# Cross-attention and gated feed-forward in one kernel: Q from a transposed x, with centred weights and the deviation applied at the eviction

## The chip, the cores and the metric

One Trainium2 chip, one of its cores. The metric is the device time of one execution, in microseconds (us). The kernel is one launch, and everything is float32 at the interface.

## What is computed

`x` and `ctx` are (8, 128, 512): eight batches of 128 rows. Attention has 16 heads, and every head has 4 interfering copies (m). All biases are present.

```
def proj(x, W, bias):
    y = (x @ W.T + bias).reshape(b, s, H, dk, M)
    return jnp.transpose(y, (0, 2, 1, 3, 4))
qh, kh, vh = proj(layernorm(x), Wq, bq), proj(ctx, Wk, bk), proj(ctx, Wv, bv)
interfere = lambda x: x + 0.1 * amp[0] * einsum('bhsdi,hij->bhsdj', x, interference)
scores  = einsum('bhqdm,bhkdm->bhqkm', interfere(qh), interfere(kh)) / sqrt(dk)
out     = einsum('bhqkm,bhkdm->bhqdm', softmax(scores, axis=3), interfere(vh))
x = x + out.reshape(b, s, dm) @ Wo.T + bo
x = x + (silu(layernorm(x) @ W_gate.T) * (layernorm(x) @ W_up.T)) @ W_down.T
layernorm(x) = (x - mean(x)) / sqrt(var(x) + eps)
```

## The kernel before

**Precision.** Products are made of three matmuls with a high and a low part of each operand (H x H, H x L, L x H). ScalarE makes the high part by a rounding copy, and VectorE subtracts it from the source to make the low part (`low`, L740). So each operand costs one instruction on each of the two engines.

**Steps.** The attention runs in 64 steps, 8 a batch, each for a pair of heads. In step g TensorE computes the scores of pair g (L980), VectorE reduces them to negated maxima (`mx`, L784, two instructions a step), and five steps later (LAGP) TensorE computes the same scores transposed with the maxima folded in (L989), ScalarE exponentiates them (L617), and TensorE multiplies by V (L1012). The maxima go through a transpose (`nm`, L1077), ScalarE's copy `nmT` and a GpSimd DMA into `Qst` (the job "shift"). TensorE's scores of step g+1 wait for the maxima of step g, which free the two PSUM banks.

**Jobs.** Everything else is a list of jobs, placed at steps by `plan()` (L100): OPERANDS, SECOND and THIRD say at which step, relative to a batch's first, its operands are made; the prologue is the two lists at steps -2 and -1. Each engine walks the steps and does its part of each job in that order, so a wait holds back everything behind it on that engine. `half` is the first six matmuls of a product of twelve, `proj` the rest or the whole. VectorE walks a step in its own order (VECTOR).

**Q before.** "norm" takes mean and variance of `x` (`moments`), GpSimd raises the variance to the power -1/2 (`rstd`), "xn" normalises `xin` in place (L831), "xT" transposes it by four TensorE transposes (L1069) into PSUM, ScalarE and VectorE split it into `xTH` and `xTL`. "proj" multiplies by the mixed Wq, and VectorE adds the bias at the eviction to `kq` (L837). "stack" transposes `kq` (L1074), splits it into `kqH` and `kqL`, which SyncE writes to `stack_scratch` in DRAM (L470). "stack_load" reads it back as `Qst` or `Kst` (L482), the operands of the scores. K goes the same way, from `ctx` (`cin`, `cH`, `cL`).

**Weights.** A job "W" multiplies a quarter of a weight by the interference matrix `BD` (L1046, four matmuls), and the engines split the result into `WH` and `WL`. Wo is loaded whole, split by ScalarE and GpSimd (L558), and "bias_dot" (L1063) multiplies V's bias by Wo; "bias_out" adds it to `bob`. In the prologue every job has a PSUM bank by its number, modulo 8 or 6, and waits for the job that had it before.

SyncE's queue carries nearly all loads in the order in which they are issued. `spare_rows(i)` (L420) fills the unused rows of one of two scratch buffers.

## Time and profile before

| | us |
|---|---|
| median of 3 runs | 426.7 |
| lowest, highest | 424.38, 427.95 |
| the profiled execution | 424.46 |
| its span, first to last instruction | 422.7 |
| granted TensorE clock, share of full | 1.00 |

The profile is of a single execution, and its span is what the trace's times count from. PE is TensorE's matmuls, PEld its weight loads, which overlap them; DVE is VectorE, ACT ScalarE, POOL GpSimd, SP SyncE. In a timeline the first number is the start, the second the length of a merged group, and what stands in brackets is the idle time ahead and its releaser. Matmuls are pipelined: the next starts before the last one's end, so starts tell the pace.

### The profile page before, as it was taken

How to read it: one execution, taken by the hardware profiler on the slowest of the kernel's cores; microseconds unless marked ns; L12 is line 12 of the kernel's file. 1: busy time of each engine (PE TensorE's matmuls, PEld its weight loads, DVE VectorE, ACT ScalarE, POOL GpSimd, SP SyncE). 2: the span in 40 equal slices, each digit the busy share in tenths (PEclk: the TensorE clock that was granted, in tenths of full speed). 3: DMA queues.
4: the chain of work that ended last, by engine and by line, in shares of the span. 5: the costliest groups of instructions: out<-in, count | busy, mean ns of one | idle time of the engine just before them, and what ended most of it. 6: DMA issues, size and time to landing. Idle time of an engine off the chain costs nothing. (4 is left out here: it accounts for less than half of the span.)

```text
span 422.7 us, 9125 instructions
## 1 busy us (share of the span) xinstructions
PE 406.5 (96%) x3612; PEld 317.4 (75%) x3612; DVE 259.5 (61%) x518; ACT 170.0 (40%) x374; POOL 56.8 (13%) x97
## 2 busy tenths in 40 slices
PE   8899899999999999998998999999999999999996
PEld 8786676777777777776676778688878888888875
DVE  3674778889898898878898557655422125122212
ACT  3541256656546555555755643443311111111110
POOL 2404222113122122212221100000000000000000
PEclk9999999999999999999999999999999999999999
DMA  9977776756766763769251262372110005000002
GB/s 227 370 233 262 220 254 199 247 159 199 246 202 233 217 214 106 228 234 311 96 159 44 79 172 76 111 239 56 62 40 0 2 0 199 2 0 0 2 0 99
DMA packets 61922, 61.25 MB, mean 145 GB/s; under 512 B 6600, under 2 KB 49608, under 8 KB 59816
## 3 DMA queue, kind: packets, MB, share of 16 engines
q1 hardware_dynamic: 58872, 60.11, 44.8%
q0 software_dynamic: 2048, 0.54, 0.6%
q8 instruction: 29, 0.48, 0.4%
q10 hardware_dynamic: 960, 0.02, 0.1%
q14 instruction: 13, 0.11, 0.1%
HBM read 41.11 MB, written 19.92 MB: 144 GB/s over the span
## 5 line engine op out<-in xcount | busy, mean ns | idle before, releaser
L617 ACT ACTIVATE PT<-PS 128x512 f32<-128x512 f32 x128 | 69.5, 595 | 72.0 <-PE PS L989 70.1
L784 DVE TENSOR_REDUCE mx<-PS 128x4 f32<-128x512 f32 x128 | 82.2, 684 | 14.8 <-PE PS L980 13.7
L574 POOL DMA_DIRECT2D Qst<-nmT x64 | 36.8, 579 | 150.8 <-ACT nmT L583 150.5
L980 PEld LDWEIGHTS PS<-Kst,Qst 24*128 24x128 f32 x512 | 33.3, 185 | 25.6 <-issue 19.3
L761 DVE SCALAR_TENSOR_TENSOR cin<-xin,PS 128x512 f32<-128x512 f32 (+1 forms) x22 | 15.1, 687 | 59.3 <-ACT xin L603 59.1
L980 PE MATMUL PS<-Kst,Qst 24*128 24x128 f32 x512 | 42.3, 283 | 2.4 <-DVE mx L784 1.1
L989 PE MATMUL PS<-Qst,Kst 26*128 26x128 f32 x512 | 42.3, 283 | 0.0
L603 ACT ACTIVATE xin<-PS 128x512 f32<-128x512 f32 (+1 forms) x22 | 13.1, 598 | 66.2 <-PE PS L912 64.2
L1012 PE MATMUL PS<-PT,Vpad 128*32 128x128 f32 x1024 | 37.9, 277 | 0.4 <-ACT reg L624 0.4
L912 PE MATMUL PS<-x2H,gH 128*128 128x512 f32 (+1 forms) x88 | 35.1, 399 | 1.4 <-DVE kq L769 1.1
L912 PE MATMUL PS<-x2H,uH 128*128 128x512 f32 (+1 forms) x88 | 34.9, 396 | 0.0
L989 PEld LDWEIGHTS PS<-Qst,Kst 26*128 26x128 f32 x512 | 33.3, 185 | 1.8 <-issue 1.8
L912 PE MATMUL PS<-x2H,gL 128*128 128x512 f32 (+1 forms) x88 | 34.4, 391 | 0.0
L912 PE MATMUL PS<-x2H,uL 128*128 128x512 f32 (+1 forms) x88 | 34.4, 390 | 0.0
L912 PE MATMUL PS<-x2L,gH 128*128 128x512 f32 (+1 forms) x88 | 34.3, 390 | 0.0
L912 PE MATMUL PS<-x2L,uH 128*128 128x512 f32 (+1 forms) x88 | 34.3, 390 | 0.0
L769 DVE SCALAR_TENSOR_TENSOR kq<-cin,PS 128x512 f32<-128x512 f32 (+1 forms) x22 | 15.1, 687 | 25.2 <-PE PS L912 24.9
L1012 PEld LDWEIGHTS PS<-PT,Vpad 128*32 128x32 f32 x1024 | 25.0, 109 | 4.3 <-ACT reg L624 0.7
L912 PE MATMUL PS<-WH,cH 128*128 128x512 f32 x64 | 27.7, 432 | 0.3 <-DVE cL L740 0.3
L912 PE MATMUL PS<-WH,cL 128*128 128x512 f32 x64 | 25.3, 395 | 0.0
L912 PE MATMUL PS<-WL,cH 128*128 128x512 f32 x64 | 25.1, 393 | 0.0
L912 PEld LDWEIGHTS PS<-x2H,gH 128*128 128x128 f32 (+1 forms) x88 | 16.3, 185 | 5.9 <-DVE kq L769 1.4
(125 smaller groups left out, 781.1 us busy)
## 6 DMA issues: line engine op xcount, KB each, us to landing
stack_scratch<-kqH SPq DMA_DIRECT2D x32, 256.0 KB, 2.9
Kst<-stack_scratch SPq DMA_DIRECT2D x8, 1024.0 KB, 5.3
Qst<-stack_scratch SPq DMA_DIRECT2D x8, 1024.0 KB, 4.8
stack_scratch<-kqL SPq DMA_DIRECT2D x16, 256.0 KB, 3.1
fin<-in_WgT_dram SPq DMA_DIRECT2D x10, 256.0 KB, 3.2
fin<-in_WuT_dram SPq DMA_DIRECT2D x10, 256.0 KB, 3.6
fin<-in_WdT_dram SPq DMA_DIRECT2D x10, 256.0 KB, 3.8
cin<-in_ctxT_dram SPq DMA_DIRECT2D x8, 256.0 KB, 5.1
```

The source lines that it names most:

```text
L574: pool.dma_start(Qst[slot(j[1])][RROWS + p:P:SLOT, u, :, :].bitcast(F32), nmT[q % 2][4 * M * p:4 * M * (p + 1), :].bitcast(F32)).then_inc( ...
L603: act.activation(th[0:mj, :], PS[0:mj, GUBANK[n][0], :], ACT.Tanh, scale=0.5).then_inc(th_ready, 1)
L617: act.activation(PT[e % PTN][:, k, :, :], PS[:, 2 + k, :].rearrange("p (c t) -> p c t", c=4), ACT.Exp, scale=DK ** -0.5).then_inc(exp_read ...
L761: dve.scalar_tensor_tensor(out=hu[0:mj, :], in0=th[0:mj, :], scalar=1.0, in1=PS[0:mj, GUBANK[n][0], :], op0=ALU.add, op1=ALU.mult).then_in ...
L769: dve.scalar_tensor_tensor(out=hf[0:mj, :], in0=hu[0:mj, :], scalar=0.5, in1=PS[0:mj, GUBANK[n][1], :], op0=ALU.mult, op1=ALU.mult).then_i ...
L784: dve.tensor_reduce(mx[:, 2 * i + k, :], PS[:, k, :].rearrange("p (m t) -> p m t", m=M), AX.X, ALU.max, negate=True).then_inc(max_ready, 1)
L912: last = pe.matmul(out_, lhs(l, i), rhs(r, i), start=(i == k == 0), stop=(i == n - 1 and k == 2))
L980: last = pe.matmul(PS[:, h, m * S:m * S + S], Q[SLOT * q:SLOT * q + RROWS, u, m, :], K[SLOT * q:SLOT * q + RROWS, u, m, :], start=True, st ...
L989: last = pe.matmul(PS[:, 2 + h, m * S:m * S + S], K[SLOT * q:SLOT * q + SROWS, u, m, :], Q[SLOT * q:SLOT * q + SROWS, u, m, :], start=True ...
L1012: last = pe.matmul(PS[32 * m:32 * m + 32, 4, 0:S], Vpad[b % 2][:, h, m, :], PT[v % PTN][:, h % 2, m, :], start=(h % PER == 0), stop=(h == ...
```

## The change

- The host also passes `xt`, x with its last two axes exchanged, and "xtin" loads it into a new tile `xc`. "xT" has no TensorE part any more: ScalarE and VectorE split `xc`. The job "xn" is gone. "norm" stays, for `rstd` alone, and `xin` is still loaded for it.
- The mean is taken out of Wq in place of x: the new job "centre" subtracts, for each of Wq's rows, its mean over the 512 inputs. VectorE sums four quarters, ScalarE adds the negative mean to three of four tiles, VectorE to the fourth. TensorE's "W" jobs of Wq wait for it.
- Q's eviction multiplies by `rstd` and adds the bias in one instruction.
- `product` waits for batch 0's weights quarter by quarter (`ready`), not for the last one.
- The prologue has batch 1's Q product and K1's stack in front of the first scores. Batch 0's V product is split over steps 0 and 1. Wo's split and "bias_dot" move to step 2, and its load ("Wo_load") behind the load of batch 0's Q stack. `Wn[3]` lies elsewhere in memory.
- A prologue job takes the PSUM bank that was used longest ago.

```
-OPERANDS = dict(norm=-10, xn=-8, xT=-6, xin=-5, half_q=-5, proj_q=-4, stack_q=-3, load_q=-1,
+OPERANDS = dict(norm=-10, xT=-6, xtin=-5, xin=-9, half_q=-5, proj_q=-4, stack_q=-3, load_q=-1,
                 split_ctx=-5, cin=-4, half_k=-1, proj_k=0, stack_k=1, load_k=3, half_v=5, proj_v=6)
 
-SECOND = dict(stack_k=0, load_k=2, half_q=0, proj_q=1, stack_q=2, load_q=4, half_v=5, proj_v=6)
-
-THIRD = dict(OPERANDS, norm=-8, xn=-7)
+SECOND = dict(stack_q=1, load_k=1, load_q=3, half_v=5, proj_v=6)
+
+THIRD = dict(OPERANDS, norm=-8, xin=-7)
...
-    for job in (*W(KW), ("split_ctx", 0), ("norm", 0), ("bias", KW), ("bias", QW), ("xn", 0), ("cin", 0), ("proj", KW, 0),
-                ("xT", 0), ("vpad",), ("xin", 0), *W(QW)[:1], ("stack", KW, 0), ("stack_load", KW, 0), *W(QW)[1:],
-                ("split_ctx", 1), ("norm", 1), ("proj", QW, 0), *W(VW)[:1], ("stack", QW, 0), ("stack_load", QW, 0)):
+    for job in (*W(KW), ("split_ctx", 0), ("bias", KW), ("bias", QW), ("cin", 0), ("centre",), ("proj", KW, 0), ("xT", 0), ("vpad",),
+                *W(QW)[:1], ("stack", KW, 0), ("xtin", 0), ("stack_load", KW, 0), *W(QW)[1:3], ("norm", 0), *W(QW)[3:], ("xin", 0),
+                ("split_ctx", 1), ("proj", QW, 0), *W(VW)[:1], ("stack", QW, 0), ("stack_load", QW, 0)):
         place(-2, *job)
-    for job in (("xn", 1), *W(VW)[1:2], ("bias", VW), *W(VW)[2:3], ("xT", 1), ("xin", 1), *W(VW)[3:], ("cin", 1),
-                ("biasT",), ("proj", KW, 1), ("Wo",), ("bias_dot",)):
+    for job in (("xT", 1), *W(VW)[1:2], ("bias", VW), ("norm", 1), *W(VW)[2:], ("xin", 1), ("xtin", 1), ("cin", 1), ("Wo_load",),
+                ("proj", KW, 1), ("half", QW, 1), ("biasT",), ("stack", KW, 1), ("proj", QW, 1)):
         place(-1, *job)
-    place(1, "bias_out")
-    place(2, "proj", VW, 0)
+    place(0, "half", VW, 0)
+    place(1, "proj", VW, 0)
+    place(2, "Wo")
+    place(2, "bias_dot")
+    place(3, "bias_out")
...
-        if n < alone:
-            BANK[j] = n % 8
+        if n < before:
+            free = range(0 if n < alone else 2, 8)
+            BANK[j] = min(free, key=lambda k: max((i for i in range(n) if BANK[banked[i]] == k), default=k - 8))
         elif j[0] == "bias_dot":
             BANK[j] = 3
-        elif n < before:
-            BANK[j] = 2 + n % 6
...
-                    sp.dma_start(xin[:, :], x[0]).then_inc(x_in, 16)
+            sp.dma_start(xc[:, :, :], columns(xt[0])).then_inc(xt_in, 16)
+            sp.dma_start(xin[:, :], x[0]).then_inc(x_in, 16)
             sp.dma_start(Wn[VW][:, :, :], columns(Wv)).then_inc(w_in[VW], 16)
-            sp.dma_start(Wn[3][:, :, :], columns(WoT)).then_inc(w_in[3], 16)
-            sp.dma_start(bob[:, :], bo).then_inc(bo_in, 16)
...
-                        multiplied(sp, "xT", b)
+                        sp.wait_ge(stat, 3 * b + 1)
                         sp.dma_start(xin[:, :], x[b + 1]).then_inc(x_in, 16)
+                    if j[0] == "xtin" and b + 1 < B:
+                        sp.wait_ge(low_x, b + 1)
+                        sp.dma_start(xc[:, :, :], columns(xt[b + 1])).then_inc(xt_in, 16)
...
+                    if j[0] == "Wo_load":
+                        sp.dma_start(Wn[3][:, :, :], columns(WoT)).then_inc(w_in[3], 16)
+                        sp.dma_start(bob[:, :], bo).then_inc(bo_in, 16)
+                        spare_rows(1)
...
-                            multiplied(sp, "bias_dot")
-                            sp.wait_ge(wo_low, 1)
+                            multiplied(sp, "W", VW, KB - 1)
...
+                        if b == 0:
+                            multiplied(sp, "bias_dot")
+                            sp.wait_ge(wo_low, 1)
...
-                        ended(act, "bias_out")
-                        act.wait_ge(wo_low, 1)
+                        multiplied(act, "biasT")
...
+                    if j[0] == "centre":
+                        act.wait_ge(summed, 2 + KB)
+                        for f in range(KB - 1):
+                            act.activation(Wn[QW][:, f, :], Wn[QW][:, f, :], ACT.Identity, bias=cen[:, f:f + 1]
+                                           ).then_inc(centred[0], 1)
...
-                        high(xTH[:, :, :], ps.rearrange("p (k t) -> p k t", k=KB))
+                        act.wait_ge(xt_in, 16 * (b + 1))
+                        if b:
+                            multiplied(act, "proj", QW, b - 1)
+                        high(xTH[:, :, :], xc[:, :, :])
...
+                        since(dve, rstd_ready, b)
                         moments(xin, x_in, 16 * (b + 1), stats, mv, ve, stat, b)
-                    if j[0] == "xn":
-
-                        dve.wait_ge(rstd_ready, b + 1)
-                        dve.tensor_scalar(xin[:, :], xin[:, :], mv[:, 0:1], rstd[:, 0:1],
-                                          ALU.subtract, ALU.mult).then_inc(xn_ready, 1)
+                    if j[0] == "centre":
+                        for k in range(KB):
+                            dve.wait_ge(wkq_in[QW][k], 16)
+                            dve.tensor_reduce(part[:, k, :], Wn[QW][:, :, k * P:k * P + P], AX.X, ALU.add, negate=True
+                                              ).then_inc(summed, 1)
+                        dve.wait_ge(summed, KB)
+                        dve.tensor_reduce(cen[:, :], part[:, :, :].rearrange("p k f -> p f k"), AX.X, ALU.add
+                                          ).then_inc(summed, 1)
+                        dve.wait_ge(summed, KB + 1)
+                        dve.tensor_scalar(cen[:, :], cen[:, :], 1.0 / D, None, ALU.mult).then_inc(summed, 1)
+                        dve.wait_ge(summed, KB + 2)
+                        dve.tensor_scalar(Wn[QW][:, KB - 1, :], Wn[QW][:, KB - 1, :], cen[:, KB - 1:KB], None, ALU.add
+                                          ).then_inc(centred[1], 1)
                     if j[0] == "proj" and j[1] != VW:
                         multiplied(dve, *j)
                         if b == 0:
                             ended(dve, "bias", j[1])
-                        dve.tensor_tensor(kq[:, :], ps, bias[j[1]][:, :], ALU.add).then_inc(dve_done, 1)
+                        if j[1] == KW:
+                            dve.tensor_tensor(kq[:, :], ps, bias[KW][:, :], ALU.add).then_inc(dve_done, 1)
+                        else:
+                            dve.wait_ge(rstd_ready, b + 1)
+                            dve.scalar_tensor_tensor(out=kq[:, :], in0=ps, scalar=rstd[b % 2][:, 0:1], in1=bias[QW][:, :],
+                                                     op0=ALU.mult, op1=ALU.add).then_inc(dve_done, 1)
...
-                        low(j, xTL[:, :, :], ps.rearrange("p (k t) -> p k t", k=KB), xTH[:, :, :]
-                            ).then_inc(dve_done, 1)
+                        low(j, xTL[:, :, :], xc[:, :, :], xTH[:, :, :]).then_inc(low_x, 1)
...
+                    if ready is not None:
+                        ended(pe, *ready, i)
...
-                if b == 0:
-                    ended(pe, "W", w, KB - 1)
                 if w == QW:
-                    ended(pe, "xT", b)
+                    pe.wait_ge(low_x, b + 1)
...
+                            if w == QW:
+                                pe.wait_ge(centred[f == KB - 1], 1 if f == KB - 1 else f + 1)
...
-                    if j[0] == "xT":
-                        pe.wait_ge(xn_ready, b + 1)
-                        for k in range(KB):
-                            last = pe.transpose(ps[:, k * S:k * S + S], xin[:, k * P:k * P + P], ident[:, :])
...
+        "xt": a["x"].transpose(0, 2, 1),
```

VectorE, the stretch of the prologue that ends with K0's stack; `part` and `cen` are the sums and negative means of Wq. Before:

```order
L740 TENSOR_TENSOR WL<-PS,WH 128x512 x4
L740 TENSOR_TENSOR cL<-cin,cH 128x512
L751 BN_STATS stats<-xin 128x6
L753 BN_AGGR mv<-stats 128x2
L755 TENSOR_SCALAR ve<-mv 128x1
L831 TENSOR_SCALAR xin<-xin,mv,rstd 128x512
L837 TENSOR_TENSOR kq<-PS,bias 128x512
L740 TENSOR_TENSOR xTL<-PS,xTH 128x512
L740 TENSOR_TENSOR WL<-PS,WH 128x512
L740 TENSOR_TENSOR kqL<-PS,kqH 128x512
```

After:

```order
L764 TENSOR_TENSOR WL<-PS,WH 128x512 x4
L764 TENSOR_TENSOR cL<-cin,cH 128x512
L856 TENSOR_REDUCE part<-Wn 128x4 x4
L859 TENSOR_REDUCE cen<-part 128x4
L862 TENSOR_SCALAR cen<-cen 128x4
L864 TENSOR_SCALAR Wn<-Wn,cen 128x512
L871 TENSOR_TENSOR kq<-PS,bias 128x512
L764 TENSOR_TENSOR xTL<-xc,xTH 128x512
L764 TENSOR_TENSOR WL<-PS,WH 128x512
L764 TENSOR_TENSOR kqL<-PS,kqH 128x512
```

The three small instructions and the normalisation ahead of `kq` have gone (the moments stand later), and seven instructions of centring stand there: four reductions, two small operations and an addition.

TensorE, from the last work ahead of step 0 to the scores of step 3. The eight-fold row with Kst is a step's scores; the rows with `xTH` are Q products, those with `cH` K or V products (three rows are a quarter, and what repeats is left out); `kq` rows are stack transposes; Wn,bvT is "bias_dot". Before:

```order
L1063 MATMUL PS<-Wn,bvT 128x512 x4
L980 MATMUL PS<-Kst,Qst 128x128 x8
L1074 MATMUL PS<-ident,kq 128x128 x4
L912 MATMUL PS<-WH,xTH 128x512
...
L980 MATMUL PS<-Kst,Qst 128x128 x8
L912 MATMUL PS<-WH,xTH 128x512
...
L980 MATMUL PS<-Kst,Qst 128x128 x8
L1077 MATMUL PS<-ident,nm 32x128
L1074 MATMUL PS<-ident,kq 128x128 x4
L1069 MATMUL PS<-ident,xin 128x128 x4
L912 MATMUL PS<-WH,cH 128x512
```

After:

```order
L1110 MATMUL PS<-ident,kq 128x128 x4
L951 MATMUL PS<-WH,xTH 128x512
...
L1018 MATMUL PS<-Kst,Qst 128x128 x8
L951 MATMUL PS<-WH,cH 128x512
...
L1018 MATMUL PS<-Kst,Qst 128x128 x8
L1110 MATMUL PS<-ident,kq 128x128 x4
L951 MATMUL PS<-WH,cH 128x512
...
L1018 MATMUL PS<-Kst,Qst 128x128 x8
L1113 MATMUL PS<-ident,nm 32x128
L1103 MATMUL PS<-Wn,bvT 128x512 x4
L1018 MATMUL PS<-Kst,Qst 128x128 x8
```

"bias_dot" stood ahead of step 0 and now stands behind step 2's `nm`; K1's `kq` transposes and batch 1's Q product moved ahead of step 0, and the transposes of `xin` are gone.

SyncE's queue, from the load of batch 0's Kst to batch 1's stack writes. Before:

```order
L482 DMA Kst<-stack_scratch 128x2048
L470 DMA stack_scratch<-kqH 128x4x128 x2
L470 DMA stack_scratch<-kqL 128x4x128
L482 DMA Qst<-stack_scratch 128x2048
L423 DMA stack_scratch<-Kst 4x2x2048
L428 DMA stack_scratch<-in_Wk_dram 16x4x768
L428 DMA stack_scratch<-in_Wk_dram 16x4x1024
L459 DMA xin<-in_x_dram 128x512
L456 DMA cin<-in_ctxT_dram 128x4x128
L470 DMA stack_scratch<-kqH 128x4x128 x2
```

After:

```order
L482 DMA stack_scratch<-kqL 128x4x128
L497 DMA Qst<-stack_scratch 128x2048
L468 DMA xin<-in_x_dram 128x512
L471 DMA xc<-in_xt_dram 128x4x128
L465 DMA cin<-in_ctxT_dram 128x4x128
L484 DMA Wn<-in_WoT_dram 128x4x512
L485 DMA bob<-in_bo_dram 128x512
L432 DMA stack_scratch<-Kst 4x2x2048
L437 DMA stack_scratch<-in_Wk_dram 16x4x768
L437 DMA stack_scratch<-in_Wk_dram 16x4x1024
L482 DMA stack_scratch<-kqH 128x4x128 x2
L482 DMA stack_scratch<-kqL 128x4x128
```

The loads of Wo and `bob`, which stood near the start of the queue, now stand behind that of Qst, and ahead of the spare rows and of batch 1's writes.

## Rows read from the trace of the kernel before

**Rows 1.** Page, busy us (share of the span) and instructions of each engine

```profile
PE 406.5 (96%) x3612; PEld 317.4 (75%) x3612; DVE 259.5 (61%) x518; ACT 170.0 (40%) x374; POOL 56.8 (13%) x97
```

**Rows 2.** What TensorE (PE) waited for in 0:50: total us, times, longest

```profile
PE PS L912 <- ACT WH L583: 1.5, 1, 1.5
...
PE PS L1046 <- DVE WL L740: 0.8, 1, 0.8
...
PE PS L1074 <- DVE kq L837: 0.7, 1, 0.7
```

**Rows 3.** TensorE's timeline: start, us, engine, line, operation, out<-in, count [idle before <-releaser]

```profile
14.63 0.60 PE L1069 MATMUL PS<-ident,xin 128*128 128x128 f32 x4
...
15.06 1.06 PE L1046 MATMUL PS<-BD,Wn 128*128 128x128 f32 x8
...
20.69 0.47 PE L912 MATMUL PS<-WH,xTH 128*128 128x512 f32 x1 [1.46 <-ACT WH L583]
...
23.53 1.05 PE L1046 MATMUL PS<-BD,Wn 128*128 128x128 f32 x8
...
26.00 1.16 PE L1046 MATMUL PS<-BD,Wn 128*128 128x128 f32 x8 [0.80 <-DVE WL L740]
...
30.46 0.49 PE L912 MATMUL PS<-WH,cH 128*128 128x512 f32 x1
...
33.33 3.59 PE L1063 MATMUL PS<-Wn,bvT 128*128 128x512 f32 x8
...
36.86 0.66 PE L980 MATMUL PS<-Kst,Qst 24*128 24x128 f32 x8
```

**Rows 4.** TensorE's timeline, first scores of steps 3, 5 and 8

```profile
47.03 0.66 PE L980 MATMUL PS<-Kst,Qst 24*128 24x128 f32 x8
...
51.71 0.33 PE L980 MATMUL PS<-Kst,Qst 24*128 24x128 f32 x2
...
59.82 0.33 PE L980 MATMUL PS<-Kst,Qst 24*128 24x128 f32 x2
```

**Rows 5.** TensorE's timeline, first scores of five later steps

```profile
67.12 0.33 PE L980 MATMUL PS<-Kst,Qst 24*128 24x128 f32 x2
...
88.31 0.33 PE L980 MATMUL PS<-Kst,Qst 24*128 24x128 f32 x2
...
91.76 0.33 PE L980 MATMUL PS<-Kst,Qst 24*128 24x128 f32 x2
...
188.78 0.33 PE L980 MATMUL PS<-Kst,Qst 24*128 24x128 f32 x2
...
191.79 0.33 PE L980 MATMUL PS<-Kst,Qst 24*128 24x128 f32 x2
```

**Rows 6.** VectorE's (DVE) timeline, same columns

```profile
10.96 0.68 DVE L740 TENSOR_TENSOR cL<-cin,cH 128x512 fp32r<-128x512 f32 x1
...
13.32 0.55 DVE L831 TENSOR_SCALAR xin<-xin,mv,rstd 128x512 f32<-128x512 f32 x1 [0.68 <-POOL rstd L546]
...
50.20 1.29 DVE L784 TENSOR_REDUCE mx<-PS 128x4 f32<-128x512 f32 x2 [0.16 <-PE PS L980]
...
65.79 1.28 DVE L784 TENSOR_REDUCE mx<-PS 128x4 f32<-128x512 f32 x2
```

**Rows 7.** ScalarE's (ACT) timeline

```profile
15.26 0.60 ACT L583 ACTIVATE xTH<-PS 128x512 fp32r<-128x512 f32 x1 [3.16 <-PE PS L1069]
```

**Rows 8.** Timeline of SyncE's queue (SPq)

```profile
30.46 0.33 SPq L482 DMA_DIRECT2D Qst<-stack_scratch  x1
```

**Rows 9.** DMA issues in 0:50: KB each, median us from issue to landing

```profile
Wn<-in_WoT_dram SPq DMA_DIRECT2D x1, 1024.0 KB, 9.0
...
Qst<-stack_scratch SPq DMA_DIRECT2D x1, 1024.0 KB, 4.8
```

**Rows 10.** Busy time by stretch, all engines, clock, DMA share, GB/s

```profile
32.50:35.00 2.50, 2.50 (x9) 1.42 (x8) 0.69 (x1) 0.70 (x1) 1.72 (x1) 1.00 0.96 403
```

**Rows 11.** GpSimd's (POOL) timeline

```profile
33.28 4.51 POOL L558 TENSOR_TENSOR WL<-Wn,WH 128x2048 fp32r<-128x2048 f32 x1 [9.64 <-ACT WH L583]
```

More of the change, by code:

```diff
@@ L59 @@
 REGION = (7, 8, 10, 11, 13, 14)
-WITHIN = ("shift", "norm", "xn", "resid", "stats2", "norm2", "h", "split_ctx", "stack_load", "xin", "cin", "xres", "x1",
+WITHIN = ("shift", "norm", "resid", "stats2", "norm2", "h", "split_ctx", "stack_load", "xtin", "xin", "cin", "xres", "x1",
           "x2", "stack", "norm_out", "oT", "xT", "x2T", "hl", "ffw", "half", "proj", "half_out", "out",
           "half_gate", "half_up", "gate", "up")
-VECTOR = ("norm", "xn", "resid", "stats2", "norm2", "split_ctx", "stack", "ffw", "proj", "up", "norm_out", "oT", "xT", "x2T",
+VECTOR = ("norm", "resid", "stats2", "norm2", "split_ctx", "stack", "ffw", "proj", "up", "norm_out", "oT", "xT", "x2T",
           "hl", "out", "gate")
@@ L124, in plan @@
             when = {1: SECOND, 2: THIRD}.get(b, OPERANDS)
-            for name in ("norm", "xn", "xT", "xin", "split_ctx", "cin"):
+            for name in ("norm", "xT", "xtin", "xin", "split_ctx", "cin"):
                 if name in when:
@@ L132, in plan @@
                     place(t + when["proj_" + name], "proj", w, b)
-                place(t + when["stack_" + name], "stack", w, b)
+                if "stack_" + name in when:
+                    place(t + when["stack_" + name], "stack", w, b)
                 place(t + when["load_" + name], "stack_load", w, b)
@@ L257, in build @@
         Wn = [None] * 4
-        for w in (2, 3, 0, 1):
+        for w in (VW, KW, QW):
             Wn[w] = sbp(f"Wn{w}", [P, KB, D])
@@ L284, in build @@
         ve = sb("ve", [P, 1])
-        rstd = sb("rstd", [P, 1])
+        rstd = [sb(f"rstd{i}", [P, 1]) for i in range(2)]
+        part = sb("part", [P, KB, KB])
+        cen = sb("cen", [P, KB])
         mx = sb("mx", [P, H, M])
@@ L321, in build @@
         w_in = [None] * 2 + [sem(f"w_in{w}") for w in range(2, 4)]
+        xt_in, summed, centred = sem("xt_in"), sem("summed"), [sem(f"centred{i}") for i in range(2)]
         x_in, c_in, xres_in = sem("x_in"), sem("c_in"), sem("xres_in")
@@ L925, in projection @@
                     X = (cH[b % 2], cL[b % 2])
[L926 removed]
+                return product(ps, lambda p, i: X[p][:, i, :], lambda p, i: (WH, WL)[p][w][:, i, :], KB, part,
+                               ("W", w) if b == 0 else None)
             def output(b, part):
```

22 lines of the change are left out of this document (12 added, 10 removed).

## The prediction

> **What bounds the kernel now.** I read the busy table first. TensorE is busy for 406.5 of 422.7 us and the next engine, VectorE, for 259.5 [rows 1]. TensorE issues its work in a fixed order, so a microsecond of matmul work removed is a microsecond gained, unless TensorE waits for the same event anyway. Next I read TensorE's waits in the first 50 us: 1.5 us for the high part of a weight, 0.8 for a low part that holds a PSUM bank, 0.7 for `kq` [rows 2]. The timeline of TensorE then places them: 1.46 us ahead of batch 0's Q product at 20.69, 0.80 ahead of a Wv block at 26.00 [rows 3], and the third ahead of the `kq` transposes in step 2. Last, the steps themselves, to see whether a removed transpose is gained or is waited away.
>
> **The transposes of x.** Four of them take 0.43 us (14.63 to 15.06) [rows 3]. In the loop their price can be read by comparing two steps with the same other work (scores, P·V, the `nm` transpose, half of an output product): 88.31 to 91.76 is 3.45 us with them, 188.78 to 191.79 is 3.01 without [rows 5]. So 0.44 us each. There are eight sets: three lie before step 3 (counted below), and batches 4 to 7 stand in steps like the first of this pair: 4 x 0.44 = 1.8 us. Batch 3's set is different. The scores behind it start at 67.12 [rows 5], and the maxima they must wait for end at 65.79 + 1.28 = 67.07 [rows 6]. Taken away, TensorE would wait for VectorE instead: I count it as nothing. The other end would be 0.44.
>
> What replaces the transposes is an extra load of 256 KB a batch, ScalarE's and VectorE's split reading SBUF, and a Q eviction that multiplies as well as adds. VectorE's subtraction of two SBUF tensors (`cL`) has the 0.68 us that its subtraction from PSUM has [rows 6], so I cost both at nothing, and VectorE drops an `xin` normalisation of 0.55 us a batch [rows 6]. The cover for the load is that its destination is free one batch ahead. If it came late, the Q product would wait by as much.
>
> **Centring (new).** VectorE ends `cL` at 10.96 + 0.68 = 11.64 [rows 6] and then reduces four quarters of Wq. No such reduction is in the trace. The nearest is the pair of maxima, 128x512 each, 1.28 us for two with the second overlapped, so about 0.6 each [rows 6]. That gives 2.5 us, to 14.1. The bounds are nothing (an earlier finish would leave only the wait for `cL`) and 0.69 each with no overlap, 2.8. Two tiny dependent operations at about 0.2 each bring 14.5. Then VectorE adds to one quarter-tile (0.55, like the `xin` row) while ScalarE adds to three; by its 0.60 us row with starts about 0.5 apart [rows 7], it finishes at 15.1, 15.6 and 16.2. TensorE is free for Wq's first block at 14.63, since the x transposes are gone, and would finish it at about 15.5 (the block's row lasts 1.06 with its tail [rows 3]). With centring it ends at about 16.5: **+1.0** us. The VectorE work behind it slips by a few tenths, which the new order covers, because `proj` now waits quarter by quarter for its weights: the 1.46 us wait [rows 3] should shrink to about 0.1, since the first three quarters (2.1 us of matmuls) hide the last conversion, even with `norm` of batch 0 now in that place. **-1.4**.
>
> **Up to the first scores** (36.86 [rows 3]): two sets of x transposes -0.9; centring +1.0; wait of Q0 -1.4; the bank wait at 26.00, which the least-recently-used banks remove, -0.8; `bias_dot` moved out, 33.33 to 36.86, -3.5; `kq` transposes of K1 moved in +0.4; batch 1's Q product moved in +2.9 (as K1's, 30.46 to 33.33) [rows 3]. Sum -2.3: first scores at 34.6. Is the operand there? Before, Q0's load was issued at 30.46 and takes 4.8 us [rows 8, 9], landing at 35.3, 1.6 us ahead of its use. The Q0 chain moves forward by about 1.2 us with the product (Q0 ends at about 22.7 where it ended at 23.5 [rows 3], and its writes no longer queue behind 1.25 MB of Wo and `bob`), so it lands at about 34.0. It is a near thing: 0.6 us of cover.
>
> **Steps 0 to 2** (36.86 to 47.03 is 10.2 us [rows 3, 4]). Out: K1's transposes 0.4, Q1's product with its split 3.1, batch 2's x transposes 0.4, the wait for `kq` 0.7. In: `bias_dot` 3.5, as before. Remaining: 9.1 us, so step 3 begins at about 43.7, **3.3 us** ahead. `bias_dot` needs Wo. Its load is now issued at about 30, right behind Q0's load. The queue moves 403 GB/s when it is full [rows 10]; 1.05 MB of Q0, 0.8 MB of x, xt and ctx and 1.05 MB of Wo take 7.2 us from about 30.5, so Wo is there at about 38. `bias_dot` wants it at 40. Cover 2 us.
>
> **Behind step 3.** VectorE now has `bob` (0.68, as `cL` [rows 6]) between step 3's and step 4's maxima. Before, those maxima ended at 50.20 + 1.29 = 51.49 and step 5's scores began at 51.71 [rows 4, 6], only 0.2 later, so I take **0.3 us** lost there. Batch 1's stacks are written behind Wo, `bob` and the spare rows. By the same 400 GB/s K1's writes land at about 43, as before, and Q1's stack at about 54 to 55, for a step 8 at about 56.5 (59.82 before [rows 4]). This hides with 1.5 to 2 us.
>
> **Sum.** 3.3 - 0.3 + 1.8 = **4.8 us**. The feed-forward part has the same instructions on TensorE and should only shift. Against the profiled run (424.46, span 422.7) this gives 419.7 and a span of 417.9. The median of the three runs is 426.7, 2.2 above the profiled one, so I forecast **421.9** for the median. A measurement of this kernel can tell about 1% (4.3 us) from no change, and 4.8 is just above that.
>
> **Rivals.**
> 1. *The prologue's gain is held back by the stack of Q0.* If its load lands no earlier than the 35.3 of before, or later because xt and `xin` are added to the queue, then TensorE waits in front of the first scores. At 36.5 to 37 the 2.3 us are gone and 2.5 remain: about 424.2. For it: the 1 MB load and its writes are serial, with 4.8 us for the load alone [rows 9]. Against: 1.3 MB leave the queue ahead of it.
> 2. *The splitting of Wo collides.* GpSimd's subtraction of 4.51 us [rows 11] ran while VectorE was nearly idle. Now it runs from about 43 to 47.5, in a loop where VectorE is full and reads two SBUF tensors for `cL`. If `cL` waited for its end, step 4's maxima would come about 1.2 to 1.5 us later and TensorE with them. GpSimd also issues the DMAs of the maxima of batch 0 behind it. They have about 1 us of slack before step 7. Gain 3.3: 423.4. The Trainium skill (GPSIMD Engine Reference, Specifications) says that GpSimd shares its SBUF interfaces with VectorE and contends with VectorE instructions that have two SBUF inputs; by that the collision exists here for `cL` and `xTL` alone, and this trace has no such instruction beside a long one of GpSimd.
> 3. *Slower.* Wo lands late for `bias_dot`. TensorE's queue stands still in step 2, because everything behind is in order. Each microsecond beyond 40 costs one. Wo took 9.0 us to land when it was issued into a full queue [rows 9]; issued at 30, that is 39 to 40, still no loss. From about 45, 15 us after its issue, the whole gain is gone, and at 50 the kernel is 5 us slower (431.9). This needs the load to be issued late as well: it stands on the queue behind Q0's load, which waits for writes, and behind the next `xin`, which waits for VectorE's `norm`.
> 4. *No more than the transposes.* If TensorE's waits in the first 45 us merely move, so that centring costs what the new order saves, the gain is 1.8 to 2.5: 424.5.
>
> **How the numbers follow.** Forecast 0.58 (own range 419.5 to 423.2); rival 1 0.13; rival 2 0.11; rival 3 0.05; rival 4 0.13. The range, 418.5 to 426, takes in batch 3's 0.44, a centring that costs nothing (-1.0), and rivals 1, 2 and 4, and adds about 1 us for the spread of a median. Faster by over 1% (below 422.4): most of the forecast's case, 0.52. Within 1%: the rest of it and nearly all of rivals 1, 2 and 4, 0.41. Slower by over 1%: rival 3 and what I overlooked, 0.07.
>
> **What would show it.** In the profile after: no transposes of `xin`; Wq's first block ending near 16.5 and batch 0's Q product near 22.7; first scores at 34 to 35 with no DMA wait ahead of them; `bias_dot` starting near 40 with no wait for a DMA; step 3 near 43.7; the four later steps 0.44 us shorter each; a span near 417.9. I am wrong if TensorE waits over 1 us at the first scores, `bias_dot` or step 8, or if VectorE's `cL` of step 3 lasts or stands longer than 0.7 us.

## The result, and the profile after

The changed kernel takes 432.66 us (median, 429.85 to 433.59) against 426.41 of before on the same chip: a ratio of 1.0133, 95% interval 1.0091 to 1.0174. It is slower by 6.2 us where the forecast was faster by 4.8. In the medians and ratios below three executions are left out, each over 1.5% longer than the fastest of its kernel: 501.44 us (e6), 790.11 (e10) and 431.46 (e12). The profiled execution took 431.77 us, with a span of 429.9 (422.7 before).

The page, in answer to [rows 1], with its row for the granted TensorE clock, in tenths of full speed, 40 slices of 10.7 us:

```profile
PE 411.5 (96%) x3580; PEld 318.7 (74%) x3580; DVE 259.0 (60%) x517; ACT 171.8 (40%) x377; POOL 56.9 (13%) x97
...
PEclk9997797999999999999999999999999999999999
```

TensorE issues 32 matmuls fewer (eight sets of four transposes) and is busy 5 us longer. Work cannot do that; the clock can. Three slices stand at 7, where before had 1.00 throughout. The windows give the level (the last three columns are granted clock, DMA share, GB/s):

```profile
38.00:39.00 1.00, 1.00 (x6) 0.50 (x6) 1.00 (x2) 0.00 (x0) 0.00 (x0) 0.75 1.04 290
39.00:48.00 9.00, 9.00 (x31) 5.72 (x32) 4.59 (x11) 4.42 (x8) 2.31 (x4) 0.50 0.79 265
48.00:49.00 1.00, 1.00 (x3) 0.51 (x2) 0.00 (x0) 0.00 (x0) 1.00 (x1) 0.63 0.75 164
```

From about 38.5 to 48.7 TensorE ran at the lower of its two levels, 1.2 GHz instead of 2.4, although it was busy all the time. A second stretch lies at 69.2 to 76, a third at 202 to 206. What TensorE did before them stands in its timeline (compare [rows 3, 4]):

```profile
14.69 0.46 PE L1086 MATMUL PS<-BD,Wn 128*128 128x128 f32 x2 [0.60 <-ACT Wn L669]
...
19.47 0.48 PE L951 MATMUL PS<-WH,xTH 128*128 128x512 f32 x1
...
22.64 1.05 PE L1086 MATMUL PS<-BD,Wn 128*128 128x128 f32 x8
...
33.95 0.40 PE L951 MATMUL PS<-WH,xTL 128*128 128x512 f32 x1
36.50 0.66 PE L1018 MATMUL PS<-Kst,Qst 24*128 24x128 f32 x8 [2.15 <-issue]
...
41.57 0.63 PE L951 MATMUL PS<-WH,cL 128*128 128x512 f32 x1
42.00 0.63 PE L951 MATMUL PS<-WH,cH 128*128 128x512 f32 x1
...
44.64 5.64 PE L1103 MATMUL PS<-Wn,bvT 128*128 128x512 f32 x8
50.21 0.66 PE L1018 MATMUL PS<-Kst,Qst 24*128 24x128 f32 x8
...
68.45 0.33 PE L1018 MATMUL PS<-Kst,Qst 24*128 24x128 f32 x2 [0.79 <-DVE mx L808]
...
202.07 0.33 PE L1018 MATMUL PS<-Kst,Qst 24*128 24x128 f32 x2 [1.91 <-DMA Qst<-nmT]
```

The work ends ahead of the first scores at 34.35, as forecast (34.6 by the sum), and then TensorE waits 2.15 us. "issue" names nothing, but the queue does: the load of Q0's stack is issued at 31.46 and takes about 5. Two us later the clock falls. Matmuls of 512 columns then start 0.43 apart (41.57, 42.00) where they start 0.23 apart at the full level, and `bias_dot` lasts 5.64 us instead of 3.59 [rows 3]. Step 3 begins at 50.21: 43.7 was forecast, and before had 47.03 [rows 4].

SyncE's queue shows why the load is late:

```profile
23.24 0.34 SPq L497 DMA_DIRECT2D Kst<-stack_scratch  x1
23.62 0.43 SPq L468 DMA_DIRECT2D xin<-in_x_dram  x1
25.02 0.92 SPq L482 DMA_DIRECT2D stack_scratch<-kqH  x2
25.99 0.51 SPq L482 DMA_DIRECT2D stack_scratch<-kqL  x1
31.46 0.33 SPq L497 DMA_DIRECT2D Qst<-stack_scratch  x1
```

The three writes were issued 0.8 us earlier than before (25.86 there). They landed 5.1 and 5.5 us later, 3.3 and 3.6 before, because the 1 MB load of `Kst`, issued 1.8 us ahead of them, and the `xin` load, 1.4 us ahead, were still moving: before had the `Kst` load 2.5 us ahead and no `xin`. So `Qst` is issued 1.0 us later than the 30.46 of [rows 8].

A ledger by step starts (before, after, and the difference; negative is earlier):

| step | before | after | difference | what happened since the row above |
|---|---|---|---|---|
| 0 | 36.86 | 36.50 | -0.36 | -2.5 of work, +2.15 wait |
| 3 | 47.03 | 50.21 | +3.18 | first fall of the clock |
| 8 | 59.82 | 62.97 | +3.15 | nothing |
| 11 | 67.12 | 70.69 | +3.57 | a wait of 0.36 at step 9, releaser not named |
| 15 | 78.67 | 85.30 | +6.63 | second fall +2.4; a wait of 0.62 at step 15, releaser not named |
| 52 | 193.91 | 198.84 | +4.93 | -1.80: four removed sets of transposes |
| 54 | 199.26 | 206.57 | +7.31 | 0.9 more wait for the maxima's DMA, third fall |
| 63 | 227.40 | 234.57 | +7.17 | nothing more to the end of the span |

### The profile page after: what moved, and what is told of

Same layout as the page of the kernel before. It is cut to its first block and busy times, and to the rows that moved or that the text cites. A ratio compares the mean times of both kernels' runs of the same rounds, so it can differ in the third digit from the quotient of the medians.

```text
span 429.9 us, 9101 instructions
## 1 busy us (share of the span) xinstructions
PE 411.5 (96%) x3580; PEld 318.7 (74%) x3580; DVE 259.0 (60%) x517; ACT 171.8 (40%) x377; POOL 56.9 (13%) x97
## 5 line engine op out<-in xcount | busy, mean ns | idle before, releaser
L1018 PEld LDWEIGHTS PS<-Kst,Qst 24*128 24x128 f32 x512 | 34.8, 192 | 30.8 <-issue 25.2
L1018 PE MATMUL PS<-Kst,Qst 24*128 24x128 f32 x512 | 43.9, 291 | 6.9 <-issue 3.1
L1050 PE MATMUL PS<-PT,Vpad 128*32 128x128 f32 x1024 | 39.7, 287 | 0.4 <-ACT reg L641 0.4
L1050 PEld LDWEIGHTS PS<-PT,Vpad 128*32 128x32 f32 x1024 | 26.1, 113 | 4.5 <-ACT reg L641 0.7
L951 PE MATMUL PS<-WH,cH 128*128 128x512 f32 x64 | 28.7, 448 | 0.2 <-DVE cL L764 0.2
```

The lines of the kernel that those rows point to most:

```text
L951: last = pe.matmul(out_, lhs(l, i), rhs(r, i), start=(i == k == 0), stop=(i == n - 1 and k == 2))
L1018: last = pe.matmul(PS[:, h, m * S:m * S + S], Q[SLOT * q:SLOT * q + RROWS, u, m, :], K[SLOT * q:SLOT * q + RROWS, u, m, :], start=True, st ...
L1050: last = pe.matmul(PS[32 * m:32 * m + 32, 4, 0:S], Vpad[b % 2][:, h, m, :], PT[v % PTN][:, h % 2, m, :], start=(h % PER == 0), stop=(h == ...
```

## Experiments

Each kernel was timed against before on the same chip; compare two kernels by their ratios, as they were not all timed on one chip. "Step 3 -1.45" means that step 3 starts 1.45 us earlier than in the profile of before. Five kernels come first, on the first fall and its cause.

**e1_fill: keep TensorE busy ahead of the first scores, change nothing else.**

```
+                    for _ in range(FILL if g == 0 else 0):        # FILL = 19
+                        pe.transpose(PS[:, 0, 0:S], ident[:, :], ident[:, :])
                     if i == 0:
                         for w in range(2):
                             pe.wait_ge(stack_in[w][b % RING], ...)
```

> The changed kernel with 19 more transposes of the identity on TensorE behind batch 1's Q product, ahead of its wait for batch 0's stacks (they write a bank that the first scores overwrite, and fill about 2.0 of the 2.15 us in which it stood). Theory A (TensorE's idle time ahead of the first scores lets its clock fall to half from 38.7 to 48.6, which costs 4 to 5 us): the granted clock stays at 1.00 between 30 and 55, the first scores stay near 36.5, step 3 begins near 45.5 instead of 50.2, and the span is 4 to 5 us shorter. Theory B (the clock falls because of what the first steps hold, bias_dot and the V product among them, or by chance): the clock still falls at 38 to 39 and the time stays within 1 us of the changed kernel's.

428.77 us, ratio 1.0064 (1.0032 to 1.0096). The operand still came when it came: step 0 at 37.07, after a wait of 0.16. But the clock stayed at 1.00 until 70, and step 3 stood at 47.02 instead of 50.21. Work that computes nothing, put where TensorE idled, took the ratio to before from 1.0133 to 1.0064 (3.9 us by the medians; the two intervals overlap by 0.0005).

The profiled execution of e1 doesn't show this gain in its length. It was the slowest of ten (431.59 us, span 429.8 against 429.9 of the changed kernel), and of the 3.2 us that it was ahead of the changed kernel at step 3, 0.6 were left at step 11 and 0.2 at step 63: TensorE caught up with VectorE (waits of 0.65 and 1.30 for maxima at steps 5 and 7), and the other two falls stayed. `bias_dot`, now at full speed, waited for Wo:

```profile
43.41 3.67 PE L1106 MATMUL PS<-Wn,bvT 128*128 128x512 f32 x8 [0.72 <-DMA Wn<-in_WoT_dram]
```

**e2_loads: K0's load behind Q0's writes.**

```
-  ... *W(QW)[:1], ("stack", KW, 0), ("xtin", 0), ("stack_load", KW, 0), *W(QW)[1:3], ...
+  ... *W(QW)[:1], ("stack", KW, 0), ("xtin", 0), *W(QW)[1:3], ...
-  ... ("stack", QW, 0), ("stack_load", QW, 0)):
+  ... ("stack", QW, 0), ("stack_load", KW, 0), ("stack_load", QW, 0)):
```

> The changed kernel with one job moved: SyncE issues the load of batch 0's Kst behind Q0's stack writes instead of ahead of them. Theory A (the 2.15 us wait is the queue's: Q0's writes, 5.5 us to land where they took 3.3 to 3.6 before, lie behind the 1 MB of Kst): the writes land near 29, Qst's load is issued near 29 instead of 31.5, both loads land near 34, TensorE waits under 0.5 us ahead of the first scores, these begin near 34.5, the clock does not fall there, and the kernel takes 6 to 7 us less than the changed one, if the second and third fall of the clock (69 to 76 and near 204) stay, and as many more as they cost if they go. Theory B (the loads are bound by their own latency): Kst's later load becomes the last, the first scores stay at 36 or later.

428.74 us, ratio 1.0062 (1.0031 to 1.0093). Q0's writes land in 2.6 and 3.5 us, `Qst` is issued at 29.81, the first scores stand at 35.76 after 1.14 of wait, and no fall follows. Step 3 is at 44.75, 2.28 us ahead of before. So the prologue can give what was forecast, to 1 us. All of it is then lost by step 8 (+3.05). The first loss is VectorE's, beside GpSimd's subtraction of Wo:

```profile
46.78 1.89 DVE L816 CAST nm<-mx 128x16 fp32r<-128x16 f32 x1
48.70 0.17 DVE L818 TENSOR_TENSOR nm<-mx,nm 128x16 fp32r<-128x16 f32 x1
```

```profile
44.10 4.54 POOL L574 TENSOR_TENSOR WL<-Wn,WH 128x2048 fp32r<-128x2048 f32 x1 [0.78 <-ACT WH L599]
```

A copy of 16 columns lasts 1.89 us and ends when GpSimd does, 44.10 + 4.54 = 48.64. It costs TensorE 1.42 at the `nm` transpose and 0.65 at the next scores. The second loss is a chain. K1's writes, issued behind Wo, `bob` and the spare rows, land only at 46.4, so Q1's writes follow late, and batch 2's `kqH` may not be overwritten before 55.70:

```profile
55.77 0.60 ACT L599 ACTIVATE kqH<-PS 128x512 fp32r<-128x512 f32 x1 [2.54 <-DMA stack_scratch<-kqL]
```

```profile
56.40 0.69 DVE L764 TENSOR_TENSOR kqL<-PS,kqH 128x512 fp32r<-128x512 f32 x1 [2.65 <-ACT kqH L599]
57.00 1.28 DVE L808 TENSOR_REDUCE mx<-PS 128x4 f32<-128x512 f32 x2
```

```profile
58.34 0.33 PE L1018 MATMUL PS<-Kst,Qst 24*128 24x128 f32 x2 [2.03 <-DVE mx L808]
```

Behind that wait of 2.03 the clock is 0.50 in 59:61, and the third fall is there as well (199 to 205). Theory A had this kernel 6 to 7 us below the changed one; it is 3.9 below.

**e3_wait: the kernel before, with one added wait and no other change.**

```
+                    if g == 0:
+                        pe.wait_ge(c_in, 48)
```

> The kernel before, in which TensorE waits ahead of step 0's scores for the load of batch 2's ctx (landing at 38.5), so that it stands idle there for about 1.7 us. Theory A (an idle stretch of this length is enough for the clock to fall, whatever the work): the clock falls to half 2 to 3 us later for some 8 us, and the kernel takes 1.7 + 3 to 5 us more. Theory B (the content of the changed steps makes it fall): the clock stays at 1.00 and at most 1.7 us are added.

432.24 us, ratio 1.0156 (1.0118 to 1.0194).

```profile
38.81 0.66 PE L982 MATMUL PS<-Kst,Qst 24*128 24x128 f32 x8 [2.32 <-DMA cin<-in_ctxT_dram]
```

The wait made step 0 1.95 us late, and step 2 was 4.65 late: the clock stood at 0.50 from 40 to 47. The old kernel with a wait of this size at this place thus lost 2.7 us on top of the wait itself. None of the new instructions is needed for it. It also showed the later fall, from 200.5 to 207, at a wait of 2.26 for the maxima's DMA that ended at 201.45: there the clock fell while TensorE still waited.

**e4_xt_only: the loaded x, the centring, the quarter waits and the banks, with the old order of the prologue around them** (batch 1's Q product, K1's stack, `Wo_load`, Wo's split and `bias_dot` where before had them).

```
+            sp.dma_start(xc[:, :, :], columns(xt[0])).then_inc(xt_in, 16)
...
+                ("biasT",), ("proj", KW, 1), ("Wo",), ("bias_dot",)):
+    place(1, "bias_out")
```

> Only the first part of the change: Q from the transposed x, centred Wq, the deviation at the eviction, the waits by quarters and the banks; the prologue's order of K1, Q1, bias_dot and Wo, and the split of V0, are those of before. Theory A (the transposes give what was forecast, and the new prologue order is what loses): bias_dot covers the landing of Q0's stack, the clock stays at 1.00 up to 60, the later steps are 0.44 us shorter four times, and the kernel takes 2 to 4 us less than before. Theory B (centring or the added loads of xt cost more than the transposes give): not faster than before.

430.53 us, ratio 1.012 (1.006 to 1.018), four runs. TensorE waits 2.79 us for Q0's stack (first scores at 37.92), the clock is 0.50 from 40 to 50, and step 3 is +4.51. The late stack and the fall need none of the reordering. Theory A had it 2 to 4 us faster than before.

**e8_xt_loads: e4_xt_only with K0's load behind Q0's writes**, the same two lines as in e2_loads.

> e4_xt_only (the first part of the change alone, bias_dot still ahead of the first scores) with batch 0's Kst load behind Q0's stack writes. Theory A (the transposed x gains its 0.44 a step, and e4_xt_only lost only by the 2.8 us wait for Q0's load and the fall of the clock behind it): Qst's load is issued near 30 instead of 32.9, the first scores begin near 35.5 with a wait under 0.5, no fall of the clock before 190, step 3 begins at or ahead of the kernel before, and the kernel takes 2 to 4 us less than the kernel before. Theory B (centring or xt costs in the first steps for another reason): step 3 stays 2 us or more behind the kernel before.

425.38 us, ratio 0.9976 (0.995 to 1.0002). First scores at 35.36 after a wait of 0.32, no fall there, step 3 -1.45. The first scores of e4 and of e8:

```profile
37.92 0.66 PE L1018 MATMUL PS<-Kst,Qst 24*128 24x128 f32 x8 [2.79 <-issue]
```

```profile
35.36 0.66 PE L1018 MATMUL PS<-Kst,Qst 24*128 24x128 f32 x8 [0.32 <-issue]
```

The step starts keep that lead until step 10, and the one move made 5.2 us between the medians of e4 and e8. It moves two loads, though: `xin`, which is issued behind K0's load in e4 (24.88), is issued at 20.97 in e8, so both leave the place ahead of Q0's writes. The nearer K0's load is ahead of the writes, the longer they take: 2.5 us ahead, 3.3 and 3.6 us (before); 1.8 us ahead, 5.1 and 5.5 (after); 0.9 us ahead, 6.1 (e4); behind them, 2.6 and 3.5 (e8). In the profiled run of e8 TensorE waited 1.97 us for the maxima's DMA until 67.16, and the clock was 0.50 from 67.1 to 74.

Theory A had e8 2 to 4 us faster than before. It is 1.5 by the medians, and its interval does not exclude that it gained nothing.

Now the later part, and rival 2.

**e7_collide: the kernel before, with one more GpSimd subtraction at steps 33 and 41**, of Wo's size, whose result nobody reads. It was executed once, so its time (430.03 us) has no interval, and only its trace is used.

```
+                if g in (33, 41):
+                    pool.tensor_tensor(junk[:, :], WH[3]..., WL[3]..., ALU.subtract)
```

> The kernel before, with one more GpSimd subtraction of 128x2048 (4.5 us, its result unused) in step 33 and one in step 41, where VectorE is full and computes the CAST of nm from SBUF to SBUF. Theory A (VectorE's CAST cannot run beside GpSimd's two-input instruction and stands until it ends): the CAST in these steps lasts until GpSimd's instruction ends, up to 4 us instead of 0.17, TensorE waits for mx behind it, and each place costs 1 to 4 us. Theory B (the long CAST of e2_loads was something else, such as its own semaphore): all CASTs stay at 0.17 us and the time is that of before.

```profile
137.69 2.20 DVE L795 CAST nm<-mx 128x16 fp32r<-128x16 f32 x1
139.92 0.17 DVE L797 TENSOR_TENSOR nm<-mx,nm 128x16 fp32r<-128x16 f32 x1
140.01 0.68 DVE L743 TENSOR_TENSOR kqL<-PS,kqH 128x512 fp32r<-128x512 f32 x1
```

```profile
135.25 4.59 POOL L580 TENSOR_TENSOR junk<-WH,WL 128x2048 f32<-128x2048 f32 x1
```

The kernel before has this CAST at 138.05 with 0.18 us. Here it ends at 139.89, GpSimd at 139.84. At the second place it is 2.18, ending at 165.68, and GpSimd at 165.64. Each place delayed the steps by about 1.15 us. So the collision of rival 2 exists. The SBUF-to-SBUF copy of 16 columns stands still until GpSimd's whole instruction is over. The maxima's reductions, which read PSUM, don't. The Trainium skill (SBUF — State Buffer, SBUF: two separate sides) says that an instruction of VectorE in a two-port mode and one of GpSimd take the shared port pair as an exclusive lock for a whole instruction, "the other fully blocks". If this copy runs in such a mode, which no run here shows, it waits by that to GpSimd's end; the trace agrees to 0.05 us.

**e5_wo_late: e2_loads with Wo's load behind batch 1's stacks (step 3), its split and `bias_dot` at step 9, `bias_out` at step 10.**

```
-    place(2, "Wo")
-    place(2, "bias_dot")
-    place(3, "bias_out")
+    place(3, "Wo_load")
+    place(9, "Wo")
+    place(9, "bias_dot")
+    place(10, "bias_out")
```

> The changed kernel with batch 0's Kst load behind Q0's stack writes, as in e2_loads, and with Wo later: its load in step 3 behind batch 1's stacks, its split and bias_dot in step 9 and bias_out in step 10, ahead of the first use of Wo. Theory A (in e2_loads the time between steps 4 and 8 was lost to Wo alone: VectorE's CAST of nm stood until GpSimd's subtraction ended, and the 1.25 MB of Wo and bob held up batch 1's stack writes, for which ScalarE's kqH of batch 2 then waited): K1's writes land by 42 instead of 46.4, the kqH of batch 2 does not wait for a DMA, no CAST lasts over 0.2 us in steps 3 to 8, the clock stays at 1.00 up to 70, step 9 begins about 4 us ahead of the kernel before counting bias_dot as not yet done (about 0.5 behind it after bias_dot), and the kernel takes 3 to 4 us less than e2_loads, near 425. Theory B (VectorE is simply too full in these steps, with or without Wo): the waits for mx stay above 1.5 us between steps 4 and 9 and the time within 1 us of e2_loads.

430.56 us, ratio 1.0103 (1.0055 to 1.0151), where Theory A had about 425. Step 3 is 3.92 us earlier than before, with `bias_dot`'s 3.5 still to come, and step 8 2.45 earlier. But TensorE waits 1.35 at the first scores, and then it catches up with VectorE: it waits 1.17 for the maxima at step 3, and the clock falls at 43 to 47, at 71 to 75 and at 200 to 204. **e6_wo_fill** adds ten spare transposes ahead of its first scores:

> e5_wo_late with 10 transposes of the identity (1.1 us) on TensorE in the wait ahead of the first scores. Theory A (the remaining wait of 1.1 us there is too short to lower the clock): same time as e5_wo_late within 0.5 us. Theory B (this wait still takes part in a later fall of the clock): up to 3 us less, and a clock nearer to 1.00.

429.36 us, ratio 1.0058 (1.0016 to 1.0099), within the interval of e5. The first wait is filled, the 1.17 for the maxima at 42.71 stays, and so does a fall behind it. This one also shows the other kind of VectorE instruction that is held, a subtraction of two SBUF operands (0.68 when it is alone):

```profile
70.58 1.97 DVE L765 TENSOR_TENSOR xTL<-xc,xTH 128x512 fp32r<-128x512 f32 x1 [0.69 <-ACT xTH L600]
```

```profile
67.48 4.53 POOL L575 TENSOR_TENSOR WL<-Wn,WH 128x2048 fp32r<-128x2048 f32 x1 [4.44 <-ACT WH L600]
```

It starts behind GpSimd and ends 0.54 us behind it, at 72.55. The CAST ended with GpSimd, while this longer one seems to have had its own work still to do; that is a reading of one instance.

Last, the third fall, and the count.

**e10_before_fill and e9_xt_fill: spare transposes at step 53, ahead of the wait for the maxima's DMA**, 12 in the kernel before, 14 in e8_xt_loads.

```
+                    for _ in range(FILL if g == 53 else 0):
+                        pe.transpose(PS[:, 0, 0:S], ident[:, :], ident[:, :])
```

> The kernel before with 12 transposes of the identity (1.3 us) on TensorE in step 53. Its own wait there is 1.05 us in the trace, and most of its other runs have a mean clock of 0.991 to 0.996 where the profiled one has 1.000. Theory A: with the wait filled the clock stays at 1.00 in all runs and the median is about 1.5 us lower (near 425), with less spread. Theory B: no change, or up to 0.3 us more for the added work.

> e8_xt_loads with 14 transposes of the identity (1.5 us) on TensorE in step 53, where it waits 1.0 to 2.3 us for the DMA of nmT in every variant. Theory A (this wait lets the clock fall near 200, for about 2 us of loss): the clock stays at 1.00 there and the kernel takes about 2 us less than e8_xt_loads, 420 to 422. Theory B (that fall has another cause): it stays and the time is that of e8_xt_loads.

Before with the fill: 425.64 us, ratio 0.9985 (0.9962 to 1.0008), not to be told from none; its runs stand closer together, 425.0 to 426.8 where before had 424.4 to 428.8. Eight of its nine have a mean clock of 0.999 or 1.00, and most of before's 0.991 to 0.996. But the ninth, the profiled one (0.996), has a fall all the same. It begins at 196.1, inside the spare transposes, behind waits of only 0.66 and 0.73 us for maxima, and the twelve last 2.61 us instead of 1.3:

```profile
193.76 0.32 PE L983 MATMUL PS<-Kst,Qst 24*128 24x128 f32 x2 [0.66 <-DVE mx L785]
...
195.81 2.61 PE L969 MATMUL PS<-ident 128*128 128x128 f32 x12 [0.73 <-DVE mx L785]
```

So the fill makes this fall rarer, by the mean clocks, and does not rule it out. e9_xt_fill: 423.81 us, **ratio 0.9938 (0.9918 to 0.9957)**, the one kernel of the study that beats before, and by 3.1 us. Theory A had it at 420 to 422. Its steps 19, 27, 35 and 43 each gain 0.44 to 0.46. Nothing falls behind step 53 in its profiled run, but nothing did in that of e8 either, behind a wait of 1.39 there; that the fill is what gains rests on the times and mean clocks (0.994 to 1.00, where e8 has 0.987 to 0.996). Its profiled run still has a short fall at 42 to 46, behind a wait of 1.02 for `bob`:

```profile
42.20 0.28 PE L1116 MATMUL PS<-ident,nm 128*32 128x128 f32 x1 [1.02 <-DVE bob L848]
```

**e12_after_fills: the changed kernel with both fills**, 19 ahead of the first scores and 14 at step 53. It shows what is left of the loss when the clock holds.

```
 (e1_fill)
                     since(pe, max_ready, 2 * g)
+                    for _ in range(14 if g == 53 else 0):
+                        pe.transpose(PS[:, 0, 0:S], ident[:, :], ident[:, :])
```

> The changed kernel with TensorE kept busy at two of its three falls of the clock: 19 spare transposes of `ident` ahead of the first scores (as in e1_fill) and 14 more at step 53 ahead of the wait for the maxima's DMA. If the clock carries these losses: 1.00 both at 38 to 48 and at 200 to 207, the fall at 70 to 76 stays, step 63 some 2 us earlier than in e1_fill against before, and about 426.8 to 427.5 us (ratio 1.000 to 1.003), where e1_fill had 428.8. If the waits themselves carry them and the clock only goes with them: the spare work of step 53 gains nothing beyond e1_fill, 428.8 or up to 1 us more.

427.26 us, ratio 1.0012 (0.9979 to 1.0045). From 432.66 it is 5.4 us down, with 33 matmuls more. Its runs have mean clocks of 0.986 to 1.00, so falls still come in some; those at 1.00 took 424.5 to 427.3. The profiled run has no fall at all, not even at 70, and a span of 423.8 where the changed kernel has 429.9:

```profile
PEclk9999999999999999999999999999999999999999
```

Its interval overlaps that of e1_fill, so the second fill's share isn't settled by the times; the traces carry it. Its waits between 65 and 75 are 0.47, 0.57 and 0.73 us.

The step starts of four kernels against before (profiled runs):

| step | after | e12: after, two fills | e8: x loaded, load moved | e9: e8 with a fill |
|---|---|---|---|---|
| 0 | -0.36 | -0.66 | -1.50 | -1.57 |
| 3 | +3.18 | -1.45 | -1.45 | +0.19 |
| 5 | +3.36 | +0.06 | -1.45 | +0.16 |
| 8 | +3.15 | +0.74 | -1.41 | +0.21 |
| 15 | +6.63 | +1.58 | +2.97 | +0.22 |
| 52 | +4.93 | -0.17 | +1.26 | -1.47 |
| 54 | +7.31 | +1.18 | +1.61 | -0.12 |
| 63 | +7.17 | +1.04 | +1.94 | -0.28 |

The profiled e12 is the changed kernel at full clock. From step 0 to 3 it takes 9.38 us (9.1 forecast), and the changed kernel takes 13.71: the first fall cost 4.3 us there. From 3 to 5 e12 loses 1.5 us of that again, most of it because its CAST lasts:

```profile
47.61 1.51 DVE L817 CAST nm<-mx 128x16 fp32r<-128x16 f32 x1
```

It ends at 49.12, and GpSimd's split of Wo at 44.54 + 4.55 = 49.09. In the changed kernel itself the slow clock had put this CAST at 52.24, just behind GpSimd's end at 52.09, where it lasted 0.17. There the fall hid the collision.

At full clock the two kernels are level, and the forecast gain still isn't there: at step 52, ahead of the second fill, e12 is 0.17 us earlier than before. It is 1.45 ahead at step 3 (3.3 forecast), loses 1.51 by step 5 (0.3 forecast), 0.68 more by step 8 and 0.84 by step 15 (nothing forecast), and gains 1.75 from there to step 52 (1.8 forecast). The second fill itself costs: step 53 is 1.36 later than step 52 against before, where the changed kernel lost 2.38 by step 54.

## Why the prediction was wrong, point by point

- **The transposes: right.** Steps 18 to 19, 26 to 27, 34 to 35 and 42 to 43 are 0.42 to 0.46 us shorter each, 0.44 forecast, in every kernel that loads x transposed.
- **Centring, the quarter waits, the banks: right.** The four reductions last 2.46 us (2.5 forecast), Wq's first block waits 0.60, 0.15 and 0.15 and ends at about 16.6 (16.5), batch 0's Q product ends at 22.64 (22.7), with no wait ahead of its start and none for a bank. The work ahead of the first scores ends at 34.35, 0.25 before the sum's 34.6.

```profile
10.91 2.46 DVE L856 TENSOR_REDUCE part<-Wn 128x4 f32<-128x512 f32 x4
```

- **"It lands at about 34.0 ... 0.6 us of cover": this step failed.** The stack was there at about 36.4 (issued at 31.46, 4.9 us to landing), and the prediction's own sign of being wrong, over 1 us of wait at the first scores, came. I moved the whole Q0 chain forward by 1.2 us; its writes were issued 0.8 us earlier, but took 5.1 and 5.5 us instead of 3.3 and 3.6, which I had left as they were. I counted on 1.25 MB of Wo and `bob` leaving the queue ahead of these writes. In the trace of before both had been issued by 10.5 and had landed by about 18.5 (9.0 and 8.8 us to landing), 7 us before the writes were issued, so their leaving gave nothing here. What was ahead was K0's megabyte. K0's load was issued 25.02 - 23.24 = 1.8 us ahead of the first write, with `xin` behind it; before it was 25.86 - 23.41 = 2.5 us ahead, and alone. Between e4 and e8 moving it, with `xin`, took the first scores from 37.92 to 35.36. This is rival 1's mechanism, which had the first scores at 36.5 to 37, but not rival 1's price.
- **The clock: missing altogether.** The sum valued a microsecond of wait at a microsecond. I had its column in [rows 10] and read 1.00 as a constant of this kernel, instead of as something that its short waits left standing. The 2.15 us at step 0 cost 4.3 more by step 3 (e12), of which 1.5 would have been lost by step 5 even at full clock. e1_fill and e3_wait show it from both sides: fill the gap of the new kernel and the fall is gone, put such a gap into the old kernel and the fall comes. In the profiled runs the two fills together take 6.1 of the 7.2 us at step 63 away (e12, +1.04). That is not the whole miss: at full clock the kernel is level with before (-0.17 at step 52), not 4.8 ahead.
- **Steps 0 to 2, 9.1 us: right at full clock** (9.38 in e12), where 0.3 are open.
- **"Wo is there at about 38", cover 2 us: wrong, small.** At full clock `bias_dot` waited 0.72 us at 43.4 (e1_fill). Rival 3's mechanism is there, at a seventh of its price, and the changed kernel didn't pay it, as it was late anyway.
- **0.3 us for `bob` behind step 3: mis-sized.** Steps 3 to 5 lost 1.5 us in e12, most of it the CAST; steps 5 to 15, which the sum had at nothing, lost another 1.5 there, behind waits of 0.32 to 0.73. Rival 2 had the collision, and its size (1.2 to 1.5), but at the wrong instruction: not `cL` or `xTL` "alone", but the 16-column copy ahead of `cL`, which has one SBUF input; `cL` follows at its 0.68.
- **K1's writes at about 43: wrong, 47.0.** They were issued from 36.78 to 40.66 and landed 8.1 to 9.1 us after, behind Wo, `bob` and the spare rows. Q1's load, forecast to land at 54 to 55, was only issued at 56.08, and step 8 did not wait for it in the changed kernel. In e2_loads, where step 3 comes early, the same queue is what stops ScalarE.
- **The feed-forward part only shifts: right**, +7.17 at step 63 and a span 7.2 longer.

The sum of the page's difference: -0.36 at step 0, +3.54 to step 3, +0.39 to step 11, +3.06 to step 15, -1.70 to step 52, +2.38 to step 54, -0.14 to step 63, together +7.2. The median's difference is 6.2, since the profiled run of before, 424.46, was one of its better ones.

What stays open: what decides whether a short wait is followed by a fall. The second fall of the changed kernel, at 69.2, came behind waits of 0.36 and 0.79, and e12's 0.47, 0.57 and 0.73 were not followed by one. e8 and e9 have the same wait of 1.02 for `bob` at 42.2; only in e9 the clock fell behind it. No run separated the cases.

## What to carry to other kernels

Where TensorE is the bound, price a new wait of two or three microseconds at two to three times its length until a run has shown that the clock holds: 1.95 us became 4.16 by step 3 in e3_wait, and 2.15 became 6.5 in the changed kernel, of which 1.5 would have been lost by step 5 anyway. And when a chain is moved forward, look at what it now queues behind: for each write or load, which large transfers were issued just ahead of it, not only how much leaves the queue. A prologue that arrives earlier than its operands or than the engine behind it gains nothing and can lose what it had; if a gap can't be closed, spare matmuls in it can be worth their time (e1, e9, e12), though where they outlast the gap they cost.
